# First attention scores from unstacked q and k parts, all stacking by transfers, and warming matmuls in a two-graph GNN kernel

## The edit

The first four score tiles (one query block, four heads) are made from `q_part` and `k_part` as they lie, in groups of 32 rows, with three matmuls each in place of one; the fourth gets the bank `ps_o`. The copies into the stacks by ScalarE and VectorE go away. The first q stack is filled by 12 transfers issued by SyncE, the first k stack by 12 transfers issued by GpSimd, each head with its own semaphore; the second k stack by 12 more that GpSimd issues behind its mask tiles. TensorE gets warming matmuls of the identity with itself: 18 ahead of the first projection, 5 and 3 between its steps, 4 ahead of the k projection, 6 ahead of the first scores. The loads change their order: the biases go through ScalarE's queue, the first mask block comes in two loads, the value weights come ahead of the stacking transfers. The tiles at which the second and third groups' projections and the values are made move later. VectorE builds a mask tile in two operations in place of three. Left out of the diff below: the declarations of semaphores, the removed wait lines and `place` of VectorE, and the case in the list of stacking transfers that skipped the second group's low k part.

```diff
...
@@ -227,21 +227,21 @@
         return group * SUBS + t
-    ACT_PLACE = 10
-    PE_Q = {1: (0, 1, 2), 2: (9, 10, 11), 3: (at(1, 3), at(1, 5), at(1, 7))}
+    PE_Q = {1: (0, 1, 3), 2: (10, 11, 12), 3: (at(1, 3), at(1, 5), at(1, 7))}
     PE_Q |= {G: tuple(at(G - 2, t) for t in (0, 1, 2)) for G in (4, 5)}
-    PE_K = {1: (2, 3, 4), 2: (11, 12, 13)} | {G: tuple(at(G - 2, t) for t in ((8, 9, 10) if G < 5 else (11, 12, 13))) for G in (3, 4, 5)}
-    HI_Q = {1: 3, 2: 12, 3: at(1, 8), 4: at(2, 6), 5: at(3, 6)}
-    LO_Q = {1: 3, 2: 13, 3: at(1, 9), 4: at(2, 7), 5: at(3, 7)}
-    HI_K = {1: 5, 2: 14, 3: at(1, 12), 4: at(2, 12), 5: at(3, 14)}
-    LO_K = {1: 5, 2: 15, 3: at(1, 13), 4: at(2, 13), 5: at(3, 15)}
+    PE_K = {1: (4, 4, 7), 2: (12, 13, 14)} | {G: tuple(at(G - 2, t) for t in ((8, 9, 10) if G < 5 else (11, 12, 13))) for G in (3, 4, 5)}
+    HI_Q = {1: 6, 2: 14, 3: at(1, 8), 4: at(2, 6), 5: at(3, 6)}
+    LO_Q = {1: 7, 2: 15, 3: at(1, 9), 4: at(2, 7), 5: at(3, 7)}
+    HI_K = {1: 8, 2: at(1, 0), 3: at(1, 12), 4: at(2, 12), 5: at(3, 14)}
+    LO_K = {1: 9, 2: at(1, 1), 3: at(1, 13), 4: at(2, 13), 5: at(3, 15)}
     PE_V = (tuple(at(1, t) for t in (1, 2, 3)), tuple(at(2, t) for t in (1, 2, 3)),
             (at(2, 15), at(3, 0), at(3, 1)), tuple(at(3, t) for t in (5, 6, 7)))
     DVE_V = (at(1, 5), at(2, 5), at(3, 3), at(3, 9))
-    PE_V0 = ((5, 5, 6), (6, 7, 7), (8, 8, 9), (9, 9, 10))
-    DVE_V0 = (7, 8, 10, 11)
-    W_V = (1, 2)
+    PE_V0 = ((6, 6, 7), (8, 8, 9), (9, 9, 10), (10, 10, 11))
+    DVE_V0 = (8, 10, 11, 12)
+    W_K, W_V = 1, (5, 5)
+    WARM = (18, 5, 3, 4, 6)
     PE_PV = ((12, 14), (4, 6))
     DVE_INVERT, ACT_O = 3, 8
@@ -258,11 +258,24 @@
     def stacked_upto(stacked, G):
-        if G < 0:
+        if G < 1:
             return 0
         if stacked is q_stacked:
-            return G * STACK_DMAS + 2 * HG * 16
-        return G * STACK_DMAS - (HG * 16 if G else 0)
+            return G * STACK_DMAS
+        return (G - 1) * STACK_DMAS
+
+    def parts_sent(eng, G, stacked):
+
+        if G == 0:
+            for sent in q_first if stacked is q_stacked else k_first:
+                eng.wait_ge(sent, 3 * 16)
+        elif G == 1 and stacked is k_stacked:
+            eng.wait_ge(k_stacked_second, STACK_DMAS)
+        elif G > 0:
+            eng.wait_ge(stacked, stacked_upto(stacked, G))
+
+    def score_bank(T):
+        return ps_o if T == HG - 1 else ps_s[T % 3]
     def group_graph(G):
         return G // DC
...
@@ -376,24 +387,23 @@
         load_columns(stage1, Wq, slice(0, P), wq_staged[0])
         load_xT(0)
         load_columns(wk_stage, Wk, slice(0, P), wk_staged[0])
-        for dst, src in ((bq_col, bq), (bk_col, bk)):
-            sp.dma_start(dst[:, :], src).then_inc(loads, 16)
-        sp.dma_start(beta_neg[:, :], beta.partition_broadcast(P)).then_inc(loads, 16)
-        load_adj(0, slice(0, 2), adj_first)
+        load_adj(0, slice(0, 1), adj_first[0])
         load_columns(stage1, Wq, slice(P, D), wq_staged[1])
+        load_adj(0, slice(1, 2), adj_first[1])
         load_columns(wk_stage, Wk, slice(P, D), wk_staged[1])
+        load_columns(wv_stage, Wv, slice(0, D), wv_staged)
         sp.wait_ge(q_hi, 1)
-        for place in (0, 2):
-            for j in range(HG):
+        for j in range(HG):
+            for place, part in ((0, 0), (2, 0), (1, 1)):
+                if j == 0 and part == 1:
+                    sp.wait_ge(q_lo, 1)
                 sp.dma_start(q_stack[0][place * HD:(place + 1) * HD, j, :].bitcast(F32),
-                             q_part[0][j * HD:(j + 1) * HD, :].bitcast(F32)).then_inc(q_stacked, 16)
-        load_columns(wv_stage, Wv, slice(0, D), wv_staged)
+                             q_part[part][j * HD:(j + 1) * HD, :].bitcast(F32)).then_inc(q_first[j], 16)
         sp.dma_start(bv_row[:, :], bv.partition_broadcast(P)).then_inc(bv_loaded, 16)
         load_adj(0, slice(2, NT), adj_loaded[0])
         stack(1, (q_side,))
         sp.wait_ge(x_lo_dve, DC)
         load_xT(1)
-        stack(1, (k_side,))
         load_adj(1, slice(0, NT), adj_loaded[1])
         stack(2)
         sp.wait_ge(wv_lo, 1)
@@ -437,7 +447,9 @@
             c = G % DC
             s, t = PASSES[part]
             for h in range(DC):
-                if G == 0 and part == 0:
+                if G == 0 and part == 0 and w is w_q:
+                    if h:
+                        keep_warm(WARM[h])
                     pe.wait_ge(x_hi, h + 1)
                 last = nc.tensor.matmul(to[:, :], w[:, s, h, c * P:(c + 1) * P], xs[:, t, h, :],
                                         start=(part == order[0] and h == 0), stop=(part == order[2] and h == DC - 1))
@@ -454,19 +466,33 @@
         def attention_scores(T):
             G, t = divmod(T, SUBS)
             n, j = divmod(t, HG)
-            if T < HG:
-                if T == 0:
-                    pe.wait_ge(q_stacked, stacked_upto(q_stacked, 0))
-                pe.wait_ge(placed_act, HG + j + 1)
-                pe.wait_ge(placed_dve, HG + j + 1)
-            elif t == 0:
+            if G == 0 and n == 1:
+                pe.wait_ge(q_first[j], 3 * 16)
+                pe.wait_ge(k_first[j], 3 * 16)
+            elif G and t == 0:
                 pe.wait_ge(q_stacked, stacked_upto(q_stacked, G))
-                pe.wait_ge(k_stacked, stacked_upto(k_stacked, G))
                 if G == 1:
-                    pe.wait_ge(placed_act, 3 * HG)
+                    pe.wait_ge(k_stacked_second, STACK_DMAS)
+                else:
+                    pe.wait_ge(k_stacked, stacked_upto(k_stacked, G))
             wait(pe, masked, T - 2)
             nc.tensor.matmul(ps_s[T % 3][:, :], q_stack[G % 3][:, j, n * P:(n + 1) * P], k_stack[G % 3][:, j, :],
                              start=True, stop=True).then_inc(s_done, 1)
+
+        def first_scores():
+
+            for n_pass, (s, t) in enumerate(((0, 0), (1, 0), (0, 1))):
+                pe.wait_ge((k_hi, q_lo, k_lo)[n_pass], 1)
+                for j in range(HG):
+                    rows = slice(j * HD, (j + 1) * HD)
+                    last = nc.tensor.matmul(score_bank(j)[:, :], q_part[s][rows, 0:P], k_part[t][rows, :],
+                                            start=(n_pass == 0), stop=(n_pass == 2))
+                    if n_pass == 2:
+                        last.then_inc(s_done, 1)
+
+        def keep_warm(times):
+            for _ in range(times):
+                nc.tensor.matmul(ps_o[:, 0:P], ident[:, :], ident[:, :], start=True, stop=True)
         def transpose_p(T):
             pe.wait_ge(exp_done, T + 1)
@@ -695,16 +721,22 @@
             last.then_inc(c_done, 1)
+        pe.wait_ge(ident_ready, 2)
+        keep_warm(WARM[0])
         for w, hi, lo, to, done in ((w_q, wq_hi, wq_lo, ps_w[0], q_done), (w_k, wk_hi, wk_lo, ps_w[1], k_done)):
+            if w is w_k:
+                keep_warm(WARM[3])
             pe.wait_ge(hi, 1)
             project_qk(0, w, to, 0, order=(0, 2, 1))
             pe.wait_ge(lo, 1)
             project_qk(0, w, to, 2, order=(0, 2, 1))
             pe.wait_ge(x_lo_dve, DC)
             project_qk(0, w, to, 1, order=(0, 2, 1)).then_inc(done, 1)
-        pe.wait_ge(ident_ready, 2)
+        keep_warm(WARM[4])
+        first_scores()
         for T in range(TILES):
-            attention_scores(T)
+            if T >= HG:
+                attention_scores(T)
             if T >= HG:
                 transpose_p(T - HG)
             share(T)
@@ -764,18 +796,8 @@
         def part_hi(G, src, done, col, part, stacked, ready):
             c = G % DC
             act.wait_ge(done, G + 1)
-            if G == 1:
-                act.wait_ge(placed_act, 2 * HG)
-                act.wait_ge(placed_dve, 2 * HG)
-            wait(act, stacked, stacked_upto(stacked, G - 1))
+            parts_sent(act, G - 1, stacked)
             nc.scalar.activation(part[0][:, :], src[:, :], ACT.Identity, bias=col[:, c:c + 1]).then_inc(ready, 1)
-
-        def place(G, src, ready, stack, where):
-
-            act.wait_ge(ready, G + 1)
-            for j in range(HG):
-                nc.scalar.copy(stack[where * HD:(where + 1) * HD, j, :],
-                               src[j * HD:(j + 1) * HD, :].bitcast(F32)).then_inc(placed_act, 1)
         def exps(T):
             G, t = divmod(T, SUBS)
@@ -847,17 +869,17 @@
             nc.scalar.activation(y[u][:, n, :], y[u][:, n, :], ACT.Identity, bias=shift2[u][:, n:n + 1],
                                  scale=rstd2[u][:, n:n + 1]).then_inc(out_act, 1)
+        for dst, src in ((bq_col, bq), (bk_col, bk)):
+            act.dma_start(dst[:, :], src).then_inc(loads, 16)
+        act.dma_start(beta_neg[:, :], beta.partition_broadcast(P)).then_inc(loads, 16)
         first_hi(w_q, stage1, slice(0, P), SCALE, wq_staged[0], wq_hi)
         for c in range(DC):
             split_x(0, c)
         first_hi(w_k, wk_stage, slice(0, P), 1.0, wk_staged[0], wk_hi)
         act.wait_ge(consts, 3)
```

(54 more changed lines are left out.)

## The program it belongs to

```python
# layer 0, per graph: N=512 nodes, D=384, H=12 heads of HD=32
q = split_heads(x @ Wq + bq); k = split_heads(x @ Wk + bk); v = split_heads(x @ Wv + bv)
scores = einsum('bhqd,bhkd->bhqk', q, k) / sqrt(HD) + beta * adj
scores = where(adj > 0, scores, -9e15)
x = layernorm(x + softmax(scores) @ v)
# then a second GNN of two layers (left and right bilinear scores, exp, weighted mean,
# layer norm, relu), a residual and a last layernorm
```

## The kernel as it stood

| | |
|---|---|
| time, median of 3 runs | 339.1 us (338.89 to 339.88) |
| profiled execution: its own time | 340.37 us |
| profiled execution: span of the slowest core | 338.6 us (the cores: 335.7 to 338.6) |
| PE (TensorE matmul) busy | 304.0 us, 90% of the span |
| DVE (VectorE) busy | 244.7 us, 72% |
| ACT (ScalarE) busy | 188.3 us, 56% |
| POOL (GpSimd) busy | 126.6 us, 37% |
| chain that ended last, by engine | PE 62%, DVE 16%, ACT 7%, issue 5%, DMA 4% |

### One profiled run, no edit

One profiled execution on the slowest core, in us unless ns is written; L12 is line 12 of the kernel. 1 busy time (PEld: TensorE's weight loads), 2 busy tenths in 40 slices (PEclk: granted clock), 3 DMA queues, 4 the chain that ended last, 5 costly groups with the idle time before them and its releaser, 6 DMA issues.

```text
span 338.6 us, 5649 instructions; the slowest of 8 cores (335.7 to 338.6 us)
## 1 busy us (share of the span) xinstructions
PE 304.0 (90%) x1940; PEld 252.0 (74%) x1940; DVE 244.7 (72%) x575; ACT 188.3 (56%) x392; POOL 126.6 (37%) x132
## 2 busy tenths in 40 slices
PE   1678999999999979999999999999899999999940
PEld 0457867787777646677779879998699987989840
DVE  2788677878878787786747963578655684598696
ACT  4568977878868867787640544137411364033431
POOL 1027339940000910044041358833351051553555
PEclk9979999999999969999999999999999999999995
DMA  6673665694432249000019300200000000000022
GB/s 149 184 144 97 174 179 124 167 286 103 101 73 66 53 90 302 20 2 2 3 25 219 122 0 2 70 2 1 0 2 0 2 1 0 2 0 1 2 93 93
DMA packets 18140, 25.02 MB, mean 74 GB/s; under 512 B 3392, under 2 KB 11072, under 8 KB 18112
## 3 DMA queue, kind: packets, MB, share of 16 engines
q1 hardware_dynamic: 18112, 24.66, 28.0%
HBM read 14.95 MB, written 1.57 MB: 49 GB/s over the span
## 4 chain that ended last, share of the span: by engine, by line
PE 62%; DVE 16%; ACT 7%; issue 5%; DMA 4%; POOL 2%; SPq 2%; POOLq 0%; DVEq 0%; ACTq 0%
PE bank L624 11%; PE bank L475 11%; PE bank L693 7%; PE bank L491 7%; PE bank L442 6%; PE bank L468 6%; PE bank L649 6%; PE bank L675 4%; PE bank L449 3%; DVE e_row L1106 3%; DMA y<-in_Wv 2%; ACT e_row L830 2%; DMA x_raw<-in_xT 2%; SPq L388 1%; DVE sm L1000 1%
## 5 line engine op out<-in xcount | busy, mean ns | idle before, releaser
L1000 DVE CUSTOM_DVE_ANT_0 sm<-bank,bias 128x512 f32<-128x512 f32 x96 | 65.7, 686 | 26.6 <-PE bank L468 25.9
L785 ACT ACTIVATE sm<-sm,least 128x512 f32<-128x512 f32 x96 | 69.5, 724 | 12.2 <-DVE least L1000 11.8
L475 PE MATMUL bank<-ident,sm 128*128 128x128 f32 x384 | 59.1, 277 | 5.1 <-DVE pT L1009 4.4
L475 PEld LDWEIGHTS bank<-ident,sm 128*128 128x128 f32 x384 | 47.9, 143 | 16.9 <-issue 6.2
L468 PE MATMUL bank<-k_stack,q_stack 96*128 96x512 f32 x96 | 43.1, 449 | 5.0 <-DMA q_stack<-q_hi_part 5.0
L442 PE MATMUL bank<-xs,weights 128*128 128x512 f32 x108 | 35.1, 445 | 7.0 <-ACT xs L762 7.0
L793 ACT COPY pT<-bank 128x512 f32<-128x512 f32 x48 | 27.8, 580 | 18.5 <-PE bank L475 18.5
L1009 DVE COPY pT<-bank 128x512 f32<-128x512 f32 x48 | 32.9, 685 | 0.0
L624 PE MATMUL bank<-xs,weights 128*128 128x512 f32 x108 | 30.0, 410 | 1.4 <-DVE m_left L1077 1.4
L1366 POOL TENSOR_TENSOR weights<-x_raw,weights 128x1152 fp32r<-128x1152 f32 x3 | 8.0, 2667 | 61.9 <-ACT weights L803 61.9
L1402 POOL TENSOR_TENSOR e_part<-e_row,e_part 128x512 fp32r<-128x512 f32 x12 | 17.0, 1416 | 37.6 <-ACT e_part L835 37.6
(11 more groups left out here) (143 smaller groups left out, 579.5 us busy)
## 6 DMA issues: line engine op xcount, KB each, us to landing
q_stack<-q_hi_part SPq DMA_DIRECT2D x48, 64.0 KB, 2.0
k_stack<-k_hi_part SPq DMA_DIRECT2D x40, 64.0 KB, 2.4
aT<-in_adjT SPq DMA_DIRECT2D x2, 1024.0 KB, 8.2
x_raw<-in_xT SPq DMA_DIRECT2D x6, 256.0 KB, 5.4
y<-in_x SPq DMA_DIRECT2D x2, 768.0 KB, 8.2
q_stack<-q_lo_part SPq DMA_DIRECT2D x20, 64.0 KB, 2.1
bias<-in_adj SPq DMA_DIRECT2D x2, 512.0 KB, 7.6
bias<-in_adj SPq DMA_DIRECT2D x1, 1024.0 KB, 8.5
```

The source lines that it names most:

```text
L475: last = nc.tensor.transpose(ps_t[T % 2][:, m * P:(m + 1) * P], sm[:, T % RING, m * P:(m + 1) * P], ident[:, :])
L785: nc.scalar.activation(tile, tile, ACT.Exp, bias=least[:, T % RING:T % RING + 1], scale=-1.0, accum_out=sums[G % 2][:, n, j:j + 1]).then_i ...
L1000: nc.vector.tensor_tensor_reduce(out=sm[:, T % RING, :], in0=ps_s[T % 3][:, :], in1=bias[u][:, t // HG, :], scale=1.0, scalar=BIG, op0=ALU ...
```

## Measured

Slower: a run takes 3.1% more time than it did.

The changed kernel takes 350.1 us (median of 4 runs, 347.76 to 350.59) beside 339.1 us of the kernel before: a ratio of 1.031, 95% interval 1.028 to 1.033. The profiled execution took 350.54 us; the cores' spans lie between 341.8 and 348.8 us, where before they lay between 335.7 and 338.6.

A forecast was written before the change was run, and what follows sets the result against it. TensorE, nearly always busy from about 30 us, was taken as the bound, so head gains carry through: first tiles 5 to 6 us earlier, a little lost to GpSimd and later value weights, about 4 us stay: 335.2 us, range 331.8 to 341.0.

The forecast's parts named there:

- "a little": At group 1's start and in the later value weights: a little of the head's gain lost, about 4 us stay.
- busy from 30 us on: Behind the head: TensorE nearly always busy from about 30 us, so the head's gain stays unless a new wait arises.
- the 5 to 6 us won at the head: At the head: direct scores, warming and freed VectorE and ScalarE bring the first tiles 5 to 6 us earlier in sum.
- Removing TensorE's idle 5.05 us ahead of the first score: Between projections (end 14.2 us) and first score (19.26 us): scores need only q and k parts, removing 5.05 us idle.
- Warming, 1.7 us and 1.5 us more: At the head: a warm engine saves about 1.7 us on the q projection, some 1.5 us more on the scores.
- Twelve score matmuls in place of four cost 2.5 us with the parts between: At the first scores: k hi (0.69 us), k lo and twelve matmuls replacing four give back some 2.5 us.
- GpSimd as the danger: Ahead of group 1: GpSimd issues k transfers at 0.6 us each; second k stack lands near 43 us, in time.
- its case for a slower kernel: At group 1: transfers cost GpSimd 1.1 us each, second stack lands at 54 us, group 5 us later, 342 us; slower 0.21.

## Looking back

### Why the prediction was wrong

It forecast 335.2 us (331.8 to 341.0), 4 us faster; the change makes the kernel 11 us slower, 350.1 beside 339.1 us.

**The main cause, for which the prediction gave up only "a little", is the tables that move work to later tiles.** Put into the kernel before, with nothing else of the change, they gave 350.1 us against 339.4, a ratio of 1.032 (1.025 to 1.039), as much as the whole change (1.031). The prediction took it that TensorE, busy from 30 us on, would keep its order of work and only begin sooner; of the 5 to 6 us won at the head it gave back 1 to 2 us for the later value weights and for GpSimd together, with no sum behind it. In fact (times are medians of the cores where no core is named):

- Values and projections were what filled TensorE between the score tiles. With the tables alone tile 4 starts 2.1 us earlier, as there is less to do ahead of it, but tile 8 starts at 33.7 us as before: from tile 5 to tile 7 TensorE waits, on the slowest core, 1.06 us for ScalarE's part of the value weights and 0.60 us for VectorE's, as these are now made at tile 5. One of the first graph's four value tiles (nine matmuls, 2.3 us at the 0.26 us that one takes in the trace) moves behind tile 8, and tiles 8 to 16 take 18.0 us in place of 15.3.
- The third group's k projection ends one tile later. ScalarE has to wait for it before it may split the next graph's x, and then does three x splits, two parts and the exponentials in a row; TensorE waits for it, and then 1.88 us for the low k part at tile 17. From tile 17 to 18 it takes 3.4 us in place of 0.8. With that projection and its parts one or two tiles earlier, in the changed kernel, this stall is gone and the kernel is 2.4 us faster (347.7 us).
- On most cores the pause takes the clock along: on the slowest, with TensorE busy for 1.50 of 4 us, the granted clock falls to 0.50 for 6.8 us. Tiles 18 to 24 take 11.0 us in place of 9.5; on the two cores that keep the clock they take 9.6. The Trainium skill, "TensorE: Matmul & The Clock Gate", section "Part 1: The HAM clock gate", says that the chip sets the clock's rate by how busy TensorE has recently been; the slowest core agrees, with the figures just given, while the two cores that kept the clock were busy for only 1.36 and 1.38 of the same 4 us.

From tile 8 to 24 this makes 33.6 us in place of 26.8 with the tables alone, 6.8 more, and in the changed kernel 33.8, 7.0 more. The rest of the change nearly cancels by tile 8: 5.0 us won by tile 6 and 6.3 lost behind it. So the changed kernel is 8.3 us late at tile 24; the cores lie further apart, too, and the slowest counts: 348.8 us with a median core of 345.3, where before it was 338.6 with 336.6.

**Removing TensorE's idle 5.05 us ahead of the first score: right in mechanism, short in size.** The first mask starts 3.1 us earlier, not 5 to 6, and tile 6 5.0 us earlier; 0.6 us of the latter is what the later tables give by themselves. What such a lead is worth at the end is not shown. Direct first scores alone, in the kernel before, moved the first mask by only 0.8 us, as VectorE still made its copies, and gave 340.3 us (ratio 1.002, 1.000 to 1.004): that small lead was lost behind tile 64, where the clock fell to a mean of 0.74 over 6 us on a core that had 1.00 before.

**Warming, 1.7 us and 1.5 us more: wrong.** The matmuls do run at the faster clock: nine of the k projection take 2.30 us, 0.26 each, where before one took 0.48. But the new order of loads brings the second x chunk later (split at 8.1 us, before at 7.0), and the warming matmuls stand in the way themselves, 1.05 us ahead of the k projection and some 0.5 us ahead of the scores. So ScalarE starts on the high k part at 14.95 us, before at 14.8. Without any warming it would be 15.8, and the changed kernel took 349.1 us, ratio 1.026 (1.024 to 1.029), beside 1.031 with it: nothing of the 0.8 us reaches the end.

**Twelve score matmuls in place of four cost 2.5 us with the parts between: about right.** From the start of the high k part (14.90 us) to the end of the last of the twelve it takes 2.2 us. The twelve take 0.97 of it, since four in different groups of 32 rows run side by side; the high and low k parts cost the rest. The Trainium skill, "TensorEngine Tiling (Array Packing)", section "Theoretical Speedup", gives up to four times for 32 rows; the trace agrees roughly, with 0.50 us for four where one matmul of 96 rows took 0.39 to 0.47.

**GpSimd as the danger: the right place, the wrong reason.** The prediction feared that GpSimd, slowed by issuing the k transfers, would bring the second k stack too late. A transfer costs GpSimd 0.50 us, less than the 0.6 assumed and far from the 1.1 of its case for a slower kernel (which, with the second group 5 us later, would give 344 us and not the 342 named), and the second k stack was issued by 46.8 us, ahead of that group at about 53. What was late was what GpSimd waits for and what it sends: the adjacency load, issued behind twelve q transfers at 21.4 us, landed at 30.7; the last k transfer took 9.1 us. These two cost the 5 us lead by tile 8: tile 6 to 7 took 3.8 us in place of 1.2, and tile 7 to 8 5.1 in place of 1.4. With the load moved ahead, tile 8 came 2.6 us earlier and the kernel took 348.5 us, 1.7 less; with that and the third group's parts early, 345.2 us.

What stays open: how the remaining 5 us of that last kernel divide. Its tile 8 starts 1.7 us earlier than before, but tiles 8 to 24 still take 30.4 us in place of 26.8, with the first graph's values and most projections still late. At the end the median core is 2 to 3 us behind before, and the rest lies in slowest cores; in the profiled execution that core (344.9 us) had waited 5.66 us for a k transfer of GpSimd's. Nor is it shown how much of the late tables the new stacking needs. The q and k parts may not be overwritten until the last transfer has read them (30.9 us on the slowest core), which bears on the second group's parts. But the third group's could go back with a gain, and direct scores with the fourth in the values' bank ran with all the early tables. The full early tables were not tried in the changed kernel.

### What to carry to other kernels

A buffer that is read by transfers, in place of being copied by an engine, may not be overwritten until the last transfer lands; ask which work really has to move for that, and price the moved work (here 11 us, put alone into the kernel before) ahead of the wait that goes away (5 us). A lead in the head only counts if the work between the tiles moves forward with it: compare landmarks along the kernel, such as the start of each tile on all cores, and not only the first one. Try each part of a large change alone in the kernel before; here such a run of the tables told what the two traces could not. Look also at what such a run leaves in place: direct scores alone showed little, as the copies that the change removes still stood ahead of the first mask.

### What the runs showed of the hardware

- Small transfers issued by GpSimd slow down beside bulk loads issued by SyncE. For the twelve transfers of 64 KB from SBUF to SBUF that fill the first k stack, the median time to landing is 2.4 to 2.6 us on the eight cores with the 512 KB adjacency load behind most of them, and 2.6 to 4.2 us with it ahead of them; one took 9.1 us, and on one core TensorE waited 5.66 us for one. GpSimd's own time for each is 0.50 us. The Trainium skill, "DMA: Bandwidth & Descriptors", section "Issuing engines are not separate DMA queues", says that transfers of all issuing engines run on the same 16 DMA engines and interleave; the runs agree, with these times.
- The cores spread: spans of 335.7 to 338.6 us before, 341.8 to 348.8 us after, and the metric takes the slowest. Transfers by GpSimd are not needed for it: with the tables alone, where GpSimd sends no part of a stack, the spans are 341.9 to 347.5 us. There, as in the changed kernel, the cores with the shortest spans kept the clock at 1.00 behind tile 18. The slowest core of the kernel before, of the changed one and of the one with the tables alone also took 25.85 us from tile 64 to 80, where most cores took 24.0; in the kernel before its clock was at 0.50 from 122 to 128 us, and core 1's at 1.00.
- A stall of TensorE behind the head can cost more than its length. After 3.98 us of idleness the granted clock was 0.50 from 30 to 34 us with TensorE busy, and three matmuls of 384 columns took 1.31 us in place of 0.77. But the same pause does not always bring it: with the tables alone, cores busy for 1.36 and 1.38 of 4 us kept the clock at 1.00, and one busy for 1.50 did not.
